# Two loads of sorted token rows issued after the last attention step instead of in attention steps 4 and 20

## The edit

Loads 3 and 4 are issued with n = 65 and n = 66 (`STEPS + 1` and `STEPS + 2`). Nothing else is changed: the same two transfers, on the same engine, into the same tile.

```diff
-            ROWS_AT, W2_AT = {4: 3, 20: 4, 51: 0, 53: 1, 55: 2}, 62
+            ROWS_AT, W2_AT = {51: 0, 53: 1, 55: 2, STEPS + 1: 3, STEPS + 2: 4}, 62
```

## What the kernel has to compute

```python
xn = _layernorm(x)
att = einsum('bhql,bhkl->bhqk', q_for_k, k_lat) * L ** (-0.5)   # causal, then softmax
y   = einsum('bhqk,bhkl->bhql', att, v_lat) @ l2o_w.T ...       # then the output projection
sel = argmax over 7 experts of sigmoid(xn @ router_w.T)
out = x + attention + 0.5 / total * shared(xn) + p / total * expert[sel](xn)
```

## Where the time went without the edit

| | us |
|---|---|
| median of 3 runs | 637.79 (635.81 to 637.87) |
| the profiled execution, its own time | 635.86 |
| its span, first to last instruction | 634.1 |
| PE busy | 568.5 (90%) |
| DVE, ACT, POOL busy | 463.0, 349.8, 408.4 |
| mean granted TensorE clock | 0.953 of 2.4 GHz |

### One profiled run, no edit

The page is one execution under the profiler, slowest core; times in us unless marked ns, Lnnn a source line. Parts: engine busy times, 40 slices in busy tenths (PEclk is TensorE's granted clock), DMA queues, the critical chain, the costliest instruction groups (busy, mean ns, idle before and its releaser), DMA issues. The chain is left out here.

```text
span 634.1 us, 12953 instructions
## 1 busy us (share of the span) xinstructions
PE 568.5 (90%) x3642; PEld 408.9 (64%) x3642; DVE 463.0 (73%) x1644; ACT 349.8 (55%) x888; POOL 408.4 (64%) x605
## 2 busy tenths in 40 slices
PE   4998789688799999999998999999999787999992
PEld 4766666445475666666565666666666564899992
DVE  6498446568678788778878887887886576677772
ACT  4952334127567677567766766776776564323230
POOL 3303766447768778677787876887875344367775
PEclk9999889859989999899999999999999897999997
DMA  9536455677856877877687777778878952133332
GB/s 287 208 132 210 156 163 182 158 169 170 188 136 142 199 175 162 194 170 185 160 182 170 171 165 189 181 166 190 172 173 200 220 165 91 42 31 35 33 33 25
DMA packets 51371, 98.01 MB, mean 155 GB/s; under 512 B 7154, under 2 KB 26482, under 8 KB 51174
## 3 DMA queue, kind: packets, MB, share of 16 engines
q1 hardware_dynamic: 33344, 71.92, 48.1%
q10 hardware_dynamic: 11462, 20.64, 10.4%
q0 software_dynamic: 6496, 4.62, 5.5%
HBM read 26.40 MB, written 19.87 MB: 73 GB/s over the span
## 5 line engine op out<-in xcount | busy, mean ns | idle before, releaser
L1634 DVE CUSTOM_DVE_ANT_0 scratch<-bank,late 128x512 bf16<-128x512 f32 (+3 forms) x512 | 226.5, 486 | 74.5 <-PE bank L1168 73.3
L1536 ACT ACTIVATE prob<-bank 128x512 f32<-128x512 f32 (+3 forms) x512 | 197.0, 441 | 85.8 <-PE bank L1182 82.9
L1168 PE MATMUL bank<-KQ 96*128 96x256 f32 (+2 forms) x512 | 178.5, 403 | 12.6 <-DMA KQ<-dkq 10.7
L1375 POOL TENSOR_SCALAR_AFFINE_SELECT prob<-prob 128x256 f32<-128x256 f32 x256 | 104.7, 414 | 87.0 <-ACT prob L1536 86.6
L1182 PE MATMUL bank<-KQ 98*128 98x256 f32 (+2 forms) x512 | 145.2, 340 | 6.0 <-DMA KQ<-mxT 4.9
L1168 PEld LDWEIGHTS bank<-KQ 96*128 96x128 f32 x512 | 95.6, 197 | 66.5 <-DVE mx L1634 31.2
L1182 PEld LDWEIGHTS bank<-KQ 98*128 98x128 f32 x512 | 96.2, 195 | 16.8 <-DMA KQ<-mxT 8.2
L1386 POOL DMA_INDIRECT out<-ye,token x38 | 59.5, 1566 | 36.8 <-DVE ye L1664 29.6
L1079 PE MATMUL bank<-prob,v_all 128*9 128x512 f32 (+3 forms) x1024 | 77.0, 442 | 0.2 <-POOL prob L1375 0.2
L1094 PE MATMUL bank<-stk,wl 96*128 96x512 f32 x120 | 55.5, 470 | 5.9 <-DVE mx L1634 2.8
L376 POOL DMA_INDIRECT sorted_x<-xn,pos x32 | 32.9, 1027 | 39.1 <-DVEq L841 30.2
(11 more groups left out here) (172 smaller groups left out, 980.0 us busy)
## 6 DMA issues: line engine op xcount, KB each, us to landing
KQ<-dkq SPq DMA_DIRECT2D x192, 256.0 KB, 4.1
stk<-latent ACTq DMA_DIRECT2D x39, 256.0 KB, 4.3
latent<-qkH SPq DMA_DIRECT2D x8, 512.0 KB
latent<-qkL SPq DMA_DIRECT2D x8, 512.0 KB
sorted_x<-pad_sb SPq DMA_DIRECT2D x10, 260.0 KB, 3.8
stk<-latent SPq DMA_DIRECT2D x9, 256.0 KB, 5.7
x<-in_x SPq DMA_DIRECT2D x8, 256.0 KB, 5.8
out<-x SPq DMA_DIRECT2D x8, 256.0 KB, 2.4
```

The source lines that it names most:

```text
L1168: nc.tensor.matmul(into[:, 0:w], KQ[0:KROWS, 1, m % SLOTS, T * b + P * q:T * b + P * (q + 1)], KQ[0:KROWS, 0, m % SLOTS, T * b:T * b + w], ...
L1375: nc.gpsimd.affine_select(out=diag, in_=diag, compare_op=ALU.is_ge, fill=0.0, base=0, pattern=[[0, 2], [1, P]], channel_multiplier=-1).the ...
L1536: nc.scalar.activation(prob[:, n % 4, cell, at:at + PW[j]], bank[home["T", n, i]][:, lo - q0:T - q0], ACT.Exp, scale=SCALE).then_inc(exp_d ...
L1634: nc.vector.tensor_tensor_reduce(scratch[:, i % 2, 0:w], bank[home["S", m, i]][:, 0:w], mask[:, T - w:T], 1.0, MASKED, ALU.add, ALU.max, m ...
```

## A guess before measuring

PE, busy 90% of 634.1 us, sets the pace, with DMA close behind. The terms -4.74 - 0.2 + 0 + 0 = -4.9 us take the median from 637.79 to 632.9 us, range 629.5 to 637.0.

## Measured

The kernel now needs 0.99% less time.

| | median, us | range | runs |
|---|---|---|---|
| before | 637.66 | 632.66 to 645.00 | 20 |
| changed | 631.39 | 624.51 to 636.86 | 20 |

The ratio is 0.9901, with a 95% interval of 0.9873 to 0.9928: 6.3 us or 1.0% faster.

A forecast was written before the change was run, and what follows sets the result against it.

The forecast's parts named there:

- Step 4: Attention, load 3's old place: without it PE's 3.54 us stall and the slow clock after it go, gaining 4.74 us.
- The landing: The fill's third part in step 4 should land after 5.4 us instead of 9.2, just ahead of PE.
- The slow clock: PE at 0.50 for 6.7 us after the stall: 1.20 us by the stretch, 3.35 by the skill's estimate.
- Step 20: Attention, load 4's old place: ACT's copy of the maxima waited for its issue; gain 0.2 us, ends 0 and 1.05.
- The new place: Issue at n = 65 and 66 costs 0, at most 0.6 us; transfers cost 0, rows there by 549.
- Hidden anyway: Rival: nobody waits for the rows and the fill was late for other reasons; 637.6 us, chance 0.07.
- The stall did not move: Rival: a fill of steps 6 to 10 is late instead; once 634.9 us, chance 0.06, twice 636.9, chance 0.08.
- ACT's queue: Rival: load 4's issue is held until load 3 lands, `copy_xT` comes 4.5 us late; 640.8 us, chance 0.03.
- PE's waits for fills: Sign in the attention: L1168 waits for fills one time less and about 6.4 us in all.

The follow-up runs named there:

- the second series: Three kernels run side by side against the kernel before: expert weights alone moved 0.9946, loads 3 and 4 alone moved 0.9957, both moved 0.9797.

## Afterwards

### Why the prediction was right

**Step 4.** Forecast 4.74 us, bounds 2.9 and 5.3. The stretch took 28.51, 28.15, 28.34 and 25.53 us in the four profiles with load 3 at its old place in step 4, and 23.25, 23.43, 23.45 and 23.41 in four without it: 27.6 - 23.4 = 4.2 us. The mechanism holds and the size is within its bounds; in the one profile in which the stall ends without a slow clock it is 2.1, below them. The landing, taken as 5.4 us, was 6.0, and 0.40 us of the wait stayed.

One step of the working was short. By it the 3.54 us go once the third part lands in time; but the maxima behind the same rows were late too, at 174.75, and would have stopped PE next. They came in time in the changed kernel because the whole load left. That the price of the whole stretch took them in was luck: the working did not have them.

**The size.** Forecast 4.9 us; measured 6.3 (4.6 to 8.1) and in the second series 2.7 (0.6 to 4.9). The two stretches together, 4.2 + 0.1 = 4.3 us, lie between the two. Whether more was gained elsewhere is not shown.

**The slow clock.** By the formula of the Trainium skill ("TensorE: Matmul & The Clock Gate", the terms table) the gain of step 4 would have been 6.9 us by estimate; the row's 4.7 was nearer to every pair of stretches. The largest difference between the kernel before and the changed one is 28.51 - 23.25 = 5.3. Against 23.4 us without the load, the profile of before leaves 28.51 - 23.4 - 3.54 = 1.6 us for its 6.7 us at 0.50.

**Step 20.** Forecast 0.2; measured 25.00 and 24.98 with load 4 in it, 24.89 and 24.87 without: 0.1 us. That the 26.27 of the profile before came from the slow clock after step 19 and not from the rows holds as well: the second profile of before has 26.30 at the same clock of 0.94, the two with load 4 in place and a clock of 1.0 have 25.0.

**The new place.** Forecast 0 for issue and transfers, and none showed: `copy_xT` follows after 0.48 instead of 0.49 us, and the rows land 45 us early.

**The rivals.** Hidden anyway fell with the experiments in step 4: the same bytes at another moment or in other pieces bring a stall back. The rule of the Trainium skill that the prediction quotes there ("DMA: Bandwidth & Descriptors", rules for kernel authors), to issue a transfer early, did not pay for load 3: its early place was the dear one. For load 4 it made a difference of 0.1 us. The stall did not move to steps 6 to 10: the stretch behind has 23.76, and no wait for a fill in steps 5 to 10 is longer than the 0.40 us. ACT's queue did not block.

**What was missed.** I expected PE's waits for fills once less often than the 8 times of before and at 6.4 us; they were 4 times and 6.8 us in the first profile after, 8 times and 9.6 us in the second, because of the late wait of some 4.5 us that the first profile of before happened not to have. And the working of step 4 rests on the fill's third part alone, while PE's wait falls on the maxima when the load is issued 0.13 us later against it.

### What to carry to other kernels

A load that nobody waits for is not free: its bytes stand in front of the transfers that somebody does wait for, and 520 KB cost 2 to 5 us in steps 4 to 7, where the fills arrive just in time. The same bytes cost 0.1 us in step 20, so a full DMA share alone does not tell: look for an engine that waits. Put such loads where the engine that sets the pace waits for no DMA, and look for every other load with the same neighbours: the expert weights, moved in the same way, gave about as much again (0.9946 alone). Price a stall from the length of like stretches of the loop; that takes in the slow clock behind it.

### What was not expected of the hardware

Two transfers of 4 KB on SP's queue, issued 1.8 us after a load of 520 KB on ACT's, let PE go on only 6.8 us after their issue (166.85 to 173.64): being small and on another queue did not help them. In the changed kernel the same two landed after 3.2 us. The order of issue within 0.13 us went with a fill of 256 KB taking 8.6 to 9.2 us (three profiles, third part 0.08 to 0.10 us behind the rows) or 5.5 us (one, 0.03 us ahead of them). And one kernel's runs spread over 12 us, 1.9%, on one core; in another series the kernel before ran from 627.36 to 652.63 us. The profiles show waits of 1 to 6 us at the end of the attention that come and go; whether they make the whole spread was not tried. Some twenty runs of each told a gain of 6 us here to within 2 us.
